# Local attention: the mask written into the score banks by ScalarE instead of added by TensorE

## The edit

The mask is no longer written by TensorE, but for the first tile of each layer. ScalarE copies it from SBUF into the four score banks (`seed`), two banks before the queries' copy and two behind it, and TensorE waits for each half's seed before that half's scores. The transposes that write into the score banks are grouped so that only the first of a bank starts and only the last stops its accumulation. On VectorE the sum of squares goes between the two moves, and its clipping and the key scaling go ahead of the output's scaling. On ScalarE the values' copy goes ahead of the inverse norms, and in the first layer `normalise` behind the seeds. On TensorE the input of i+2 is turned ahead of the keys of i+1 instead of after the output. The diff, without the list of semaphore names:

```diff
@@ -2087,6 +2087,16 @@
 
         def rotated(t):
             return t.rearrange("p (h d) -> p h d", h=LH)
+
+        def mask_of(i):
+            form = 0 if at(i)[0] == 0 else 2 - (at(i)[0] + 1) % 2
+            return mask[:, form:form + 1].broadcast_to([P, 2, 2 * P])
+
+        def turn_group(pe, bank, sources):
+            for c, src in enumerate(sources):
+                t = nc.tensor.matmul(bank[:, c * P:(c + 1) * P], src, ident[:], start=(c == 0), stop=(c == 3),
+                                     is_transpose=True, skip_group_check=True)
+            return t
 
         with nc.Block() as block:
             @block.sync
@@ -2232,6 +2242,14 @@
                 def move(i, hf):
                     act.wait_ge(s_tp, 2 * (F + i) + hf + 1)
                     nc.scalar.copy(pT[:, hf, 4:8].rearrange("p k n -> p (k n)"), psw[:, hf, 1]).then_inc(s_pTb, 1)
+
+                def seed(i, hf):
+
+                    if hf:
+                        act.wait_ge(s_pTa, 2 * (F + i - 1) + 2)
+                    for i2 in range(2):
+                        c = nc.scalar.copy(psw[:, hf, i2].rearrange("p (h n) -> p h n", h=2), mask_of(i))
+                    c.then_inc(s_seed, 1)
 
                 def copy_sums(i):
                     act.wait_ge(s_riTp, F + i + 1)
@@ -2261,12 +2279,14 @@
                         act.wait_ge(S["mlp"]["w_in"], (L + 1) * MLP_LOADS)
                         for k in range(KD):
                             norm.affine_chunk(act, I0, 0, k, psa[:, k])
+                    if i + 1 < TILES:
+                        copy_values(i + 1)
+                        inverse_norms(i + 1)
+                        seed(i + 1, 0)
+                        copy_queries(i + 1)
+                        seed(i + 1, 1)
                     if L == 0 and i + 3 < TILES:
                         normalise(i + 3)
-                    if i + 1 < TILES:
-                        inverse_norms(i + 1)
-                        copy_values(i + 1)
-                        copy_queries(i + 1)
                     if i + 2 < TILES:
                         copy_input(i + 2)
                     if L == 0 and i + 4 < TILES:
@@ -2329,6 +2349,9 @@
                     dve.wait_ge(s_sq, F + i + 1)
                     nc.vector.tensor_reduce(ss[:, b], sq[:].rearrange("p (h d) -> p h d", d=LHD), AX_X,
                                             ALU.add).then_inc(s_ss, 1)
+
+                def clip_squares(i):
+                    j, b, _ = at(i)
                     dve.wait_ge(s_ss, F + i + 1)
                     nc.vector.scalar_tensor_tensor(out=ss[:, b], in0=ss[:, b], scalar=1e-24, in1=ss[:, b], op0=ALU.max,
                                                    op1=ALU.max).then_inc(s_ssm, 1)
@@ -2385,6 +2408,7 @@
                 rotate_queries(0)
                 rotate_keys(0)
                 sum_squares(0)
+                clip_squares(0)
                 scale_keys(0)
                 copy_keys(0)
                 if L == 0:
@@ -2399,12 +2423,14 @@
                         rotate_keys(i + 1)
                     invert_sums(i)
                     move(i, 0)
+                    if i + 1 < TILES:
+                        sum_squares(i + 1)
                     move(i, 1)
                     if i + 1 < TILES:
-                        sum_squares(i + 1)
+                        clip_squares(i + 1)
+                        scale_keys(i + 1)
                     scale_output(i)
                     if i + 1 < TILES:
-                        scale_keys(i + 1)
                         copy_keys(i + 1)
                     add_output(i)
                     if L == 0 and i + 4 < TILES:
@@ -2455,15 +2481,10 @@
                                                 t1[:, b, INNER + c * P:INNER + (c + 1) * P], ident[:])
                     t.then_inc(s_kTp, 1)
 
-                def masks(i):
-                    j, b, _ = at(i)
-                    if i:
-                        pe.wait_ge(s_riT, F + i)
-                    form = 0 if j == 0 else 2 - (j + 1) % 2
+                def first_masks():
                     for hf in range(2):
                         for i2 in range(2):
-                            nc.tensor.matmul(psw[:, hf, i2].rearrange("p (h n) -> p h n", h=2), identb[:],
-                                             mask[:, form:form + 1].broadcast_to([P, 2, 2 * P]),
+                            nc.tensor.matmul(psw[:, hf, i2].rearrange("p (h n) -> p h n", h=2), identb[:], mask_of(0),
                                              start=True, stop=False, skip_group_check=True)
 
                 def scores(i):
@@ -2473,6 +2494,8 @@
                     if i == 0:
                         pe.wait_ge(s_pad, (L + 1) * 3)
                     for hf in range(2):
+                        if i:
+                            pe.wait_ge(s_seed, 2 * (L * (TILES - 1) + i - 1) + hf + 1)
                         for h in range(2):
                             for i2 in range(2):
                                 hh, r = hf * 4 + h * 2 + i2, i2 * LHD
@@ -2483,18 +2506,15 @@
 
                 def turn(i, hf):
                     pe.wait_ge(s_e, 2 * (F + i) + hf + 1)
-                    for h in range(4):
-                        for kb in range(2):
-                            t = nc.tensor.transpose(psw[:, hf, h // 2, (h % 2 * 2 + kb) * P:(h % 2 * 2 + kb + 1) * P],
-                                                    pr[:, hf, h, kb * P:(kb + 1) * P], ident[:])
+                    for i2 in range(2):
+                        t = turn_group(pe, psw[:, hf, i2], [pr[:, hf, i2 * 2 + h, kb * P:(kb + 1) * P]
+                                                            for h in range(2) for kb in range(2)])
                     t.then_inc(s_tp, 1)
 
                 def turn_sums(i):
                     pe.wait_ge(s_spread, F + i + 1)
                     pe.wait_ge(s_pTa, 2 * (F + i) + 1)
-                    for c in range(KI):
-                        t = nc.tensor.transpose(psw[:, 0, 0, c * P:(c + 1) * P], spread[:, c * P:(c + 1) * P], ident[:])
-                    t.then_inc(s_riTp, 1)
+                    turn_group(pe, psw[:, 0, 0], [spread[:, c * P:(c + 1) * P] for c in range(KI)]).then_inc(s_riTp, 1)
 
                 def values(i, hf):
                     j, b, _ = at(i)
@@ -2534,7 +2554,7 @@
                 turn_keys(0)
                 if L == 0:
                     pe.wait_ge(s_masks, 32)
-                masks(0)
+                first_masks()
                 for i in range(TILES):
                     scores(i)
                     if i + 1 < TILES:
@@ -2551,11 +2571,11 @@
                     values(i, 1)
                     if i + 1 < TILES:
                         turn_queries(i + 1)
-                        masks(i + 1)
+                    if i + 2 < TILES:
+                        turn_input(i + 2)
+                    if i + 1 < TILES:
                         turn_keys(i + 1)
                     output(i)
-                    if i + 2 < TILES:
-                        turn_input(i + 2)
 
 
 def load_attention_weights(sp, a, S, layer):
```

More of the change, by code:

```diff
@@ L2071, in local_attention @@
         (s_qTp, s_kTp, s_qT, s_kT, s_s, s_top, s_nb, s_e, s_tp, s_pTa, s_pTb, s_pv, s_ri, s_spread, s_riTp, s_riT, s_oT,
-         s_out, s_y, s_xs) = (
+         s_out, s_y, s_seed, s_xs) = (
             sem[n] for n in ("qTp", "kTp", "qT", "kT", "scores", "top", "nb", "exp", "tp", "pTa", "pTb", "pv", "ri", "spread",
-                             "riTp", "riT", "oT", "out", "y", "shifted"))
+                             "riTp", "riT", "oT", "out", "y", "seed", "shifted"))
         def at(i):
@@ L2817, in attention_buffers @@
     attention = ("w_in carry scale_in angles_in0 angles_in1 angles_in2 angles_in3 pad stats mv lnv rstd nmr xn ymul in tab hTp hT q k v vcp t1 t2 krot krope rope sq "
-                 "ss ssm lnss rn sc8 ksc qTp kTp qT kT scores top nb exp tp pTa pTb pv ri spread riTp riT oT out y shifted shifted_first")
+                 "ss ssm lnss rn sc8 ksc qTp kTp qT kT scores top nb exp tp pTa pTb pv ri spread riTp riT oT out y seed shifted shifted_first")
     S["loc"] = {name: m.sem(f"loc_{name}") for name in attention.split()}
```

## What the kernel has to compute

```python
h = shift_token(x)
q, k, v = split(h @ wqkv, 3)                     # to heads
q = l2norm(q) * q_scale; k = l2norm(k) * k_scale
q, k = rotary_xpos(q, k)
sim = einsum('bhwid,bhwjd->bhwij', q * 8.0, k)   # 128 queries x 256 keys
mask = (i < j) | (i > j + 128) | (j == -1)
attn = softmax(where(mask, -finfo.max, sim))
out = einsum('bhwij,bhwjd->bhwid', attn, v)
x = x + out @ wo
```

## Where the time went without the edit

| what | value |
|---|---|
| time, median of 3 runs | 3306.76 us (3304.83 to 3310.69) |
| the profiled execution's own time | 3304.26 us |
| span of its trace | 3302.5 us |
| busy in the span: PE, DVE, ACT, POOL | 95%, 59%, 47%, 22% |
| 2700 to 2800 us (local attention, second layer): PE, DVE, ACT, POOL busy | 99.91, 72.50, 58.99, 16.79 us of 100 |
| granted TensorE clock in that stretch | 1.00 of full speed |
| scores of two tiles in a row begin at | 2701.30 and 2716.92 us: 15.62 us a tile |
| scores of local attention, first and last start | 1781.2 and 3031.6 us |

### Its profile

The page is one execution under the profiler, slowest core; times in us unless marked ns, Lnnn a source line. Parts: engine busy times, 40 slices in busy tenths (PEclk is TensorE's granted clock), DMA queues, the critical chain, the costliest instruction groups (busy, mean ns, idle before and its releaser), DMA issues. The chain is left out here.

```text
span 3302.5 us, 46679 instructions
## 1 busy us (share of the span) xinstructions
PE 3148.5 (95%) x15444; PEld 1825.9 (55%) x15445; DVE 1953.0 (59%) x4751; ACT 1568.3 (47%) x3527; POOL 710.9 (22%) x847
## 2 busy tenths in 40 slices
PE   8899998998999989999998999999999999999999
PEld 4455555555666663333335666665555666666555
DVE  6999996451111136666655887885323777776332
ACT  5666662221222226666665666664222566565221
POOL 1000002550000035555533232221001111112111
PEclk9999999999999999999999999999999999999999
DMA  9800004112111121111001000000001000000000
GB/s 331 292 1 0 1 1 151 36 50 97 44 46 46 43 77 28 29 30 29 25 13 41 9 10 8 11 7 30 0 0 35 9 10 10 8 9 5 13 13 26
DMA packets 114253, 134.09 MB, mean 41 GB/s; under 512 B 14478, under 2 KB 100342, under 8 KB 113786
## 3 DMA queue, kind: packets, MB, share of 16 engines
q1 hardware_dynamic: 106042, 109.54, 10.2%
q0 software_dynamic: 7872, 21.77, 2.1%
q10 hardware_dynamic: 128, 0.10, 0.0%
HBM read 60.30 MB, written 60.83 MB: 37 GB/s over the span
## 5 line engine op out<-in xcount | busy, mean ns | idle before, releaser
L1801 DVE CUSTOM_DVE_ANT_0 sb_win_masked<-ps_win_pss,sb_win_around 128x384 f32<-128x384 f32 (+1 forms) x512 | 256.4, 538 | 178.4 <-PE ps_win_pss L1929 178.3
L2438 PE MATMUL ps_loc_psa<-sb_stk_w,sb_loc_hT 128*128 128x512 f32 x768 | 349.8, 605 | 2.7 <-ACT sb_loc_hT L2194 2.7
L2227 ACT ACTIVATE sb_loc_pr<-ps_loc_psw,sb_loc_nb,sb_loc_sc 128x256 f32<-128x256 f32 x512 | 281.2, 568 | 119.1 <-DVE sb_loc_nb L2359 119.1
L1929 PE MATMUL ps_win_pss<-sb_win_kT,sb_win_q 32*128 32x384 f32 (+1 forms) x1024 | 231.8, 524 | 36.1 <-DVE sb_win_qtok L1801 34.2
L1663 ACT ACTIVATE sb_win_pT<-ps_win_pst 128x512 f32<-128x512 f32 x368 | 199.8, 595 | 126.3 <-PE ps_win_pst L1940 124.5
L2438 PEld LDWEIGHTS ps_loc_psa<-sb_stk_w,sb_loc_hT 128*128 128x128 f32 x768 | 141.8, 191 | 178.7 <-issue 178.7
L749 PE MATMUL ps_rec_psp<-sb_rec_hT,sb_rec_w 128*128 128x512 f32 x512 | 231.2, 595 | 0.8 <-DVE sb_keep_modf L504 0.8
L2675 ACT ACTIVATE sb_mlp_gl<-ps_mlp_ps,sb_stk_col 128x512 f32<-128x512 f32 x96 | 65.9, 687 | 332.4 <-PE ps_mlp_ps L2767 332.3
L2721 DVE SCALAR_TENSOR_TENSOR sb_mlp_hid<-ps_mlp_ps,sb_stk_col,sb_mlp_gl 128x512 f32<-128x512 f32 (+1 forms) x112 | 75.1, 672 | 244.8 <-ACT sb_mlp_gl L2675 244.5
L2140 POOL TENSOR_TENSOR sb_loc_t<-sb_loc_t 128x512 f32<-128x512 f32 x64 | 81.5, 1273 | 618.3 <-DVE sb_loc_t L2308 618.3
L1940 PE MATMUL ps_win_pst<-sb_win_qm,sb_win_kT 32*128 32x512 f32 x736 | 213.1, 652 | 1.5 <-ACT sb_win_pT L1663 0.8
(11 more groups left out here) (355 smaller groups left out, 6638.1 us busy)
## 6 DMA issues: line engine op xcount, KB each, us to landing
sorted_tokens<-sb_rec_blank SPq DMA_DIRECT2D x9, 4224.0 KB, 30.3
sb_exp_rows<-sorted_tokens SPq DMA_DIRECT2D x71, 128.0 KB, 2.0
expert_results<-sb_exp_res SPq DMA_DIRECT2D x71, 128.0 KB, 1.7
sb_moe_w_in<-in_L_ffn_w_in_eDF SPq DMA_DIRECT2D x8, 512.0 KB, 10.6
sb_moe_w_sw<-in_L_ffn_w_swiglu_eDF SPq DMA_DIRECT2D x8, 512.0 KB, 10.7
sb_exp_w_out<-in_L_ffn_w_out_eFD POOLq DMA_DIRECT2D x8, 512.0 KB, 8.8
sb_stk_angles<-in_angles SPq DMA_DIRECT2D x32, 128.0 KB, 3.8
sb_stk_xs_b<-sb_stk_y SPq DMA_DIRECT2D x64, 63.5 KB
```

What stands on the lines that cost most here:

```text
L1801: nc.vector.tensor_tensor_reduce(masked[:, pair % 2, j, 0:keys], pss[:, (n + j) % PLAIN, 0:keys], around[:, first:first + keys], 1.0, -3e3 ...
L1929: nc.tensor.matmul(pss[:, n % PLAIN, 0:len(keys) * P], q[rows, u % RINGS, g], kT[rows, keys[0]:keys[-1] + 1].rearrange("p a n -> p (a n)") ...
L2227: e = nc.scalar.activation(pr[:, hf, h], psw[:, hf, h // 2, h % 2 * 256:h % 2 * 256 + 256], ACT.Exp, scale=sc8[:, b, hh:hh + 1], bias=nb[: ...
L2438: t = nc.tensor.matmul(psa[:, c], hT[:, b, k, 1 - k:P + 1 - k], w[:, k, c * 512:(c + 1) * 512], start=(k == 0), stop=(k == KD - 1))
```

## A guess before measuring

TensorE, busy without gaps in local attention, was taken as the limit; mask products' 1.04 us less waits left 0.47 us a tile, over 62 tiles about 29 us of 3306.8, giving 3278 us, range 3260 to 3297.

## On the chip

Faster: a run takes 1.6% less time than it did.

The changed kernel takes 3253.23 us (median of 8 runs, 3246.41 to 3260.74) against 3307.16 us (8 runs, 3304.83 to 3310.69) for the kernel before: a ratio of 0.9836, with a 95% interval of 0.9823 to 0.9848, or 53.9 us less. The profiled execution took 3252.83 us. The forecast was 3278 us, 3260 to 3297: the direction was right and the gain was almost twice the forecast.

The account below looks back on a forecast made before the run.

Parts of the forecast that it names:

- TensorE is the limit: it is busy without gaps: Local attention, 64 tiles over both layers: the next tile's scores begin only when output and the turning of the input are through.
- VectorE's chain: Earlier norm's clip, logarithm, exponential, key scaling and small scale end at 2713.95 instead of later; output scaled to about 2714.65.
- the products' price: Four mask products leave TensorE; next work had started 1.04 us after the masks, the most the change can give per tile.
- The values' second half: VectorE's sum of squares between the moves ends the second at about 2712.23, not 2711.12; TensorE waits some 0.35 us.
- The output product was to wait for the scaled output: TensorE, through its earlier work at 2714.5, waits for output scaled to about 2714.65; output starts at 2714.7 instead of 2714.88.
- TensorE was to be through queries, input and keys at 2714.5: TensorE's work ahead of the output product ends at 2714.5, before the scaled output is ready.
- From the output product to the scores: Input already turned, so scores follow output by 1.73 us, at 2716.45 instead of 2716.92.
- The strongest way to the other side: ScalarE's mask copies cost twice the estimate: second seed some 0.65 us late, 0.2 us a tile lost, about 3318 us.

## Afterwards

### Why the prediction was right in direction and too small by half

The main cause of the gain, as shown: four mask products of 0.86 us a tile leave TensorE, and VectorE's new order has the keys ready when TensorE gets to them. Neither pays by itself. A tile took 15.62 us before and takes 14.72 us now. With the products back on TensorE and the new order kept the kernel took 3302.8 us (0.9980 to 1.0001 of before; a tile 15.58 us); with the mask on ScalarE and the old orders on VectorE and TensorE it took 3304.8 us (0.9989 to 1.0009; a tile 15.62 us); with both 3253.2 us (0.9823 to 0.9848). In the second of these, the old orders without products, TensorE stood idle for 0.88 us a tile, waiting for the scaled keys, exactly where the products had been. Once the products are gone, VectorE's new order is worth 0.68 us a tile and the input turned ahead of the keys 0.22 us: with VectorE's old order put back the tile took 15.40 us, with the input turned late 14.94 us.

The forecast said: "TensorE is the limit: it is busy without gaps". That was true of the rows and wrong about the limit. In the kernel before, the turned keys' start was set by VectorE's key scaling (it ended at 2714.33, the keys started at 2714.38), and the products filled the time. The rows of the kernel before, the same tile as in its rows above:

```profile
2709.56 0.69 DVE L2367 COPY sb_loc_pT<-ps_loc_psw 128x512 f32<-128x512 f32 x1 [0.40 <-PE ps_loc_psw L2488]
...
2712.85 0.66 PE L2447 MATMUL ps_loc_psa<-sb_keep_ident,sb_loc_t 128*128 128x128 f32 x4
...
2713.65 0.68 DVE L2341 TENSOR_TENSOR sb_loc_t<-sb_loc_t,sb_loc_rn 128x512 f32<-128x512 f32 x1
...
2714.38 0.42 PEld L2454 LDWEIGHTS ps_loc_psa<-sb_keep_ident,sb_loc_t 128*128 128x128 f32 x4 [0.51 <-DVE sb_loc_t L2341]
2714.38 0.66 PE L2454 MATMUL ps_loc_psa<-sb_keep_ident,sb_loc_t 128*128 128x128 f32 x4
...
2716.61 0.38 PE L2431 MATMUL ps_loc_psa<-sb_keep_ident,sb_stk_y 128*128 128x128 f32 x2
```

TensorE's loading of the keys as weights (PEld) is idle before it until the key scaling ends, while its products (PE) show no gap. The forecast did follow VectorE's chain, and so took less than the products' price. By that price alone, 62 times 1.04 us or 64 us, it would have come nearer to the 53.9 us measured than with its 29 us, but by luck: products taken away alone gave nothing.

The forecast took 1.04 us as what the products give. Measured with nothing waiting behind them they take 0.86 us; 0.18 us was the hidden wait. The new order removes that wait too, so the term stood, for another reason than the one given, which is luck.

The step that failed is the chain of VectorE, "clip, logarithm, exponential, key scaling and the small scale ... to 2713.95, and only then is the output scaled, to about 2714.65". This is what VectorE and ScalarE do from the first move to the scaled output, and the forecast added whole durations and handovers for it. From the start of the first move to the end of the scaled output that makes 5.09 us (2709.56 to 2714.65); measured it was 4.48 us (2662.96 to 2667.44). The rows overlap: where VectorE has no other engine to wait for, its next operation starts 0.08 to 0.09 us before the row ahead of it ends. Five such places make some 0.42 of the 0.61 us; the rest is mostly handovers, which were shorter than the forecast had them. The rows of the kernel before already showed the overlap: the sum of squares started at 2711.04, the move ahead of it ended at 2711.12. The Trainium skill, in "Perfetto Trace Analysis", section "Optimizing Scalar/DVE Operations", says that part of the profiled latency of such an operation overlaps with the next one; this case's trace agrees, with those 0.08 to 0.09 us.

Three terms were too large, the first two by this chain, all counted from the start of the values:

- The values' second half was to wait "some 0.35 us"; the values' part grew from 1.90 to 2.09 us, 0.19. That is 0.16 us of the error.
- The output product was to wait for the scaled output by some 0.22 us (its scores at 2716.45 less 1.73, against 2714.5). The scaled output ended at 2667.44, the output product's first weights were loaded at 2667.50, right behind those of the keys: no wait is seen. That is 0.22 us.
- TensorE was to be through queries, input and keys at 2714.5, 3.55 us after the start of the values with the wait of 0.35 us in it, so 3.20 us of its own; it was 3.24 us with 0.19 us of wait, so 3.05 us. That is 0.15 us. The forecast gave no working for its 3.20 us, so why it was too large is open.

From the output product to the scores the forecast had 1.73 us, which is the distance from the output to the turned input before (2714.88 to 2716.61); it was 1.83 us, 0.10 us the other way. In sum 0.16 + 0.22 + 0.15 - 0.10 = 0.43 us a tile: the difference between the 0.47 forecast and the 0.90 measured, 27 us over 62 tiles; the totals, 3278 and 3253.2 us, are 24.8 us apart.

The strongest way to the other side, dear copies on ScalarE, did not come: they took 1.09 and 1.11 us for two, where the forecast had 0.59 us for one, and the second pair ended 1.7 us before the scores needed it.

### What to carry to other kernels

An engine without gaps is not yet the limit: look at what releases the work behind the piece that is to be removed, and ask when that work could start if the piece were gone. If its input is ready only then, the removal buys nothing until the input's chain is shortened too, and the two changes have to be priced together. Price such a chain by the distances between starts in the trace, not by durations and handovers: nine short steps gave an error of 0.6 us here, more than the gain that was forecast per tile.

### What the runs showed of the hardware

The four products of 512 columns cost 0.86 us when TensorE's next work was ready, while their row is 1.03 us long in both kernels that have them (the kernel before and the one with the products put back). So here a row of TensorE hid a wait of 0.18 us behind it: the row's length did not change, only the distance to the next start did. The products start 0.22 us apart, but each is listed as 0.38 us long. ScalarE's rows overlap as VectorE's do. Its mask copies by line (busy us, mean ns of one, idle before), kernel after, 2600 to 3000 us:

```profile
L2251 ACT CAST ps_loc_psw<-sb_stk_mask 128x512 f32<-128x512 bf16 x104 | 57.2, 585 | 0.0
```

One is 0.585 us long, yet two in a row take 1.09 us, so the second starts some 0.5 us after the first. The transposes into the score banks, grouped by bank in the change, keep their time: 16 rows in 1.91 us before and after.
